# Sweep layer of a four-layer block: line buffers and PSUM sums with the image index innermost

## The diff under test

The six carries, the buffers `both`, `even_part`, `known`, `old` and `new`, and the views of the PSUM banks are laid out [place, image] where they were [image, place]. A tap's moving data, a window of 32 of 36 places of eight images, was eight pieces of 32 elements and is one piece of 256. `state` keeps its layout: ScalarE's copies now permute the indices, with a step of eight elements in `old` and `new`. The sums of the odd convolution have 33 places where they had 34 (its first tap is computed for 264 columns in place of 272). The number of instructions is the same.

```diff
@@ -2207,12 +2207,12 @@
-            mem.sbuf(name, [C, B, WIDE], FP32R) for name in ("even_hi", "even_lo", "odd_hi", "odd_lo", "both_hi", "both_lo"))
-        both = mem.sbuf("both", [C, B, N])
-        even_part = mem.sbuf("even_part", [C, B, N])
-        known = mem.sbuf("known", [C, B, N])
-        old = mem.sbuf("old", [C, 2, B, N])
-        new = mem.sbuf("new", [C, 2, B, N])
+            mem.sbuf(name, [C, WIDE, B], FP32R) for name in ("even_hi", "even_lo", "odd_hi", "odd_lo", "both_hi", "both_lo"))
+        both = mem.sbuf("both", [C, N, B])
+        even_part = mem.sbuf("even_part", [C, N, B])
+        known = mem.sbuf("known", [C, N, B])
+        old = mem.sbuf("old", [C, 2, N, B])
+        new = mem.sbuf("new", [C, 2, N, B])
@@ -2225,8 +2225,8 @@
-        as_lines = lambda ap, n: ap[:, 0:B * n].rearrange("c (b n) -> c b n", b=B)
-        p_even, p_odd, p_both = as_lines(conv_even, N), as_lines(conv_odd, EDGE + N), as_lines(conv_both, N)
+        as_lines = lambda ap, n: ap[:, 0:B * n].rearrange("c (n b) -> c n b", b=B)
+        p_even, p_odd, p_both = as_lines(conv_even, N), as_lines(conv_odd, 1 + N), as_lines(conv_both, N)
@@ -2273,13 +2273,21 @@
+        def by_place(ap):
+            return ap.rearrange("c b n -> c n b")
+        def by_image(ap):
+            return ap.rearrange("c n b -> c b n")
...
-            return ap[:, :, EDGE:EDGE + N]
+            return ap[:, EDGE:EDGE + N, :]
@@ -2354,12 +2362,12 @@
-                        last = pe.matmul(target[:, :, first:first + count], matrix(s, part, kind, j), moving[:, :, at:at + count],
+                        last = pe.matmul(target[:, first:first + count, :], matrix(s, part, kind, j), moving[:, at:at + count, :],
...
-            shifted = [(1, 0, N + EDGE, 1), (2, 0, N, 2), (0, EDGE, N, EDGE), (-1, EDGE, N, EDGE - 1)]
+            shifted = [(1, 0, N + 1, EDGE), (2, 0, N, EDGE + 1), (0, 1, N, EDGE), (-1, 1, N, EDGE - 1)]
@@ -2402,22 +2410,22 @@
-                act.activation(old[:, 0, :, :], line(s, place(s, j), 0), ACT.Copy).then_inc(even_in, 1)
+                act.activation(by_image(old[:, 0, :, :]), line(s, place(s, j), 0), ACT.Copy).then_inc(even_in, 1)
...
-                act.activation(old[:, 1, :, :], line(s, place(s, j), 1), ACT.Copy).then_inc(odd_in, 1)
+                act.activation(by_image(old[:, 1, :, :]), line(s, place(s, j), 1), ACT.Copy).then_inc(odd_in, 1)
...
-                act.activation(line(s, place(s, j), 0), new[:, 0, :, :], ACT.Copy).then_inc(even_out, 1)
+                act.activation(line(s, place(s, j), 0), by_image(new[:, 0, :, :]), ACT.Copy).then_inc(even_out, 1)
...
-                act.activation(line(s, place(s, j), 1), new[:, 1, :, :], ACT.Copy).then_inc(odd_out, 1)
+                act.activation(line(s, place(s, j), 1), by_image(new[:, 1, :, :]), ACT.Copy).then_inc(odd_out, 1)
@@ -2499,11 +2507,11 @@
-            remainders(line(0, 0, 0), line(0, 0, 1), 1)
+            remainders(by_place(line(0, 0, 0)), by_place(line(0, 0, 1)), 1)
...
-            remainders(line(2, 0, 0), line(2, 0, 1), CARRIES[2] + 1)
+            remainders(by_place(line(2, 0, 0)), by_place(line(2, 0, 1)), CARRIES[2] + 1)
@@ -2525,8 +2533,8 @@
-                dve.tensor_scalar(carry[:, :, :].rearrange("c b x -> c (b x)"), zero, 0.0, None, ALU.mult).then_inc(edges_zero, 1)
-            dve.tensor_scalar(known[:, :, :].rearrange("c b x -> c (b x)"), zero[:, 0:B * N], 0.0, None, ALU.mult).then_inc(known_ready, 1)
+                dve.tensor_scalar(carry[:, :, :].rearrange("c x b -> c (x b)"), zero, 0.0, None, ALU.mult).then_inc(edges_zero, 1)
+            dve.tensor_scalar(known[:, :, :].rearrange("c x b -> c (x b)"), zero[:, 0:B * N], 0.0, None, ALU.mult).then_inc(known_ready, 1)
@@ -2556,7 +2564,7 @@
-                dve.tensor_tensor(new_even, p_odd[:, :, 1:1 + N], even_part[:, :, :], ALU.add).then_inc(even_summed, 1)
+                dve.tensor_tensor(new_even, p_odd[:, 0:N, :], even_part[:, :, :], ALU.add).then_inc(even_summed, 1)
@@ -2564,7 +2572,7 @@
-                dve.tensor_tensor(known[:, :, :], p_odd[:, :, EDGE:EDGE + N], even_part[:, :, :], ALU.add).then_inc(known_ready, 1)
+                dve.tensor_tensor(known[:, :, :], p_odd[:, 1:1 + N, :], even_part[:, :, :], ALU.add).then_inc(known_ready, 1)
@@ -2578,8 +2586,8 @@
-            split_even(line(0, 0, 0))
-            split_odd(line(0, 0, 0), line(0, 0, 1), 1)
+            split_even(by_place(line(0, 0, 0)))
+            split_odd(by_place(line(0, 0, 0)), by_place(line(0, 0, 1)), 1)
@@ -2588,8 +2596,8 @@
-            split_even(line(2, 0, 0))
-            split_odd(line(2, 0, 0), line(2, 0, 1), CARRIES[2] + 1)
+            split_even(by_place(line(2, 0, 0)))
+            split_odd(by_place(line(2, 0, 0)), by_place(line(2, 0, 1)), CARRIES[2] + 1)
```

## The program it belongs to

```python
def conv1d(x, w):
    return jax.lax.conv_general_dilated(x, w, window_strides=(1,), padding=[(PAD, PAD)], dimension_numbers=('NCH', 'OIH', 'NCH'))

def sweep_fwd(seq, w):
    def step(carry, row):
        new = row + jax.nn.relu(conv1d(carry, w))
        return (new, new)
    _, out = jax.lax.scan(step, seq[0], seq[1:])
    return jnp.concatenate([seq[:1], out], axis=0)
...
rows = jnp.transpose(x, (2, 0, 1, 3))
rows = sweep_fwd(rows, wd)
rows = sweep_bwd(rows, wu)
x = jnp.transpose(rows, (1, 2, 0, 3))
cols = jnp.transpose(x, (3, 0, 1, 2))
cols = sweep_fwd(cols, wr)
cols = sweep_bwd(cols, wl)
```

## Where the time went without the edit

| | |
|---|---|
| median of 3 runs | 5874.34 us (5872.79 to 5879.55) |
| profiled execution, its own time | 5873.65 us |
| its span in the profile | 5871.9 us |
| mean granted TensorE clock | 0.907 |
| TensorE busy, whole span | 4826.6 us (82%) |
| VectorE / ScalarE / GpSimd busy, whole span | 4095.5 / 3137.9 / 2837.5 us |
| last layer's steps | about 4510 to 5855 us of the span |
| TensorE busy, 5150 to 5300 us | 150.00 of 150.00 us, granted clock 1.00 |
| VectorE / ScalarE / GpSimd busy, 5150 to 5300 us | 82.79 / 92.01 / 55.84 us |

### Profiler output for the unedited kernel

One profiled execution on the slowest core, in us unless ns is written; L12 is line 12 of the kernel. 1 busy time (PEld: TensorE's weight loads), 2 busy tenths in 40 slices (PEclk: granted clock), 3 DMA queues, 4 the chain that ended last, 5 costly groups with the idle time before them and its releaser, 6 DMA issues. The chain is left out here.

```text
span 5871.9 us, 127208 instructions
## 1 busy us (share of the span) xinstructions
PE 4826.6 (82%) x46150; PEld 3795.6 (65%) x46150; DVE 4095.5 (70%) x7785; ACT 3137.9 (53%) x5832; POOL 2837.5 (48%) x2148
## 2 busy tenths in 40 slices
PE   2887878787878787842876875999997999999996
PEld 1655555555656565622544543777777999999996
DVE  5767777776767777767987956999984555555554
ACT  1666666565656566641433424666653544456664
POOL 1535454453535454432543524888882333333364
PEclk9888989898988898965988987999998999999998
DMA  4000000000000000022433421011103000000357
GB/s 146 16 31 16 31 16 31 16 25 22 21 26 17 26 20 16 16 70 91 133 124 102 134 70 53 35 46 41 43 32 134 0 0 0 0 0 0 29 49 151
DMA packets 359128, 268.74 MB, mean 46 GB/s; under 512 B 289440, under 2 KB 290720, under 8 KB 352544
## 3 DMA queue, kind: packets, MB, share of 16 engines
q1 hardware_dynamic: 355264, 258.30, 15.4%
q10 hardware_dynamic: 3424, 4.59, 0.2%
HBM read 156.27 MB, written 67.11 MB: 38 GB/s over the span
## 5 line engine op out<-in xcount | busy, mean ns | idle before, releaser
L527 POOL TENSOR_TENSOR l_probs<-l_probs,l_inv 128x1024 f32<-128x1024 f32 x256 | 492.5, 1929 | 570.3 <-DVE l_inv L937 569.8
L1967 POOL TENSOR_TENSOR l_sum<-l_sum,l_prod 128x1024 f32<-128x1024 f32 x224 | 538.6, 2405 | 111.3 <-ACT l_prod L2064 92.8
L2147 DVE SCALAR_TENSOR_TENSOR l_acc<-l_xpad,l_w,l_acc 128x1024 f32<-128x1024 f32 x448 | 574.5, 1289 | 14.8 <-ACT l_acc L2048 1.3
L606 PEld LDWEIGHTS l_upper<-l_rows_T,l_hats 128*64 128x64 f32 x16384 | 516.1, 142 | 86.8 <-issue 85.0
L773 ACT ACTIVATE l_probs<-l_probs,l_shift 128x256 f32<-128x256 f32 x1024 | 506.9, 496 | 103.6 <-DVE l_shift L922 102.0
L606 PE MATMUL l_upper<-l_rows_T,l_hats 128*64 128x64 f32 x16384 | 551.4, 227 | 0.2 <-issue 0.2
L513 POOL TENSOR_TENSOR l_hats<-l_table,l_place 128x256 f32<-128x256 f32 x256 | 180.4, 705 | 765.4 <-PE l_upper L606 393.2
L590 PE MATMUL l_lower<-l_hats,l_rpe 32*128 32x256 f32 x4096 | 316.1, 425 | 262.6 <-issue 119.7
L517 POOL TENSOR_TENSOR l_hats<-l_table,l_place 128x1024 f32<-128x1024 f32 x256 | 498.7, 1948 | 0.0
L898 DVE TENSOR_SCALAR l_hats<-l_hats 128x1280 f32<-128x1280 f32 x256 | 373.2, 1458 | 168.7 <-ACT l_hats L751 168.5
L2559 DVE TENSOR_TENSOR l_sums_ps<-l_conv_odd,l_even_part 128x256 f32<-128x256 f32 x250 | 108.1, 432 | 453.4 <-PE l_conv_odd L2357 405.5
(11 more groups left out here) (325 smaller groups left out, 11891.6 us busy)
## 6 DMA issues: line engine op xcount, KB each, us to landing
l_xleft<-l_xt SPq DMA_DIRECT2D x64, 283.5 KB
l_xright<-l_xt SPq DMA_DIRECT2D x64, 283.5 KB
stat_xs<-in_x SPq DMA_DIRECT2D x8, 2048.0 KB, 23.0
l_hats<-in_x SPq DMA_DIRECT2D x8, 2048.0 KB, 7.7
l_xraw<-in_x SPq DMA_DIRECT2D x8, 2048.0 KB, 8.8
after_layer<-l_xraw SPq DMA_DIRECT2D x64, 256.0 KB, 2.0
l_xblk<-after_layer SPq DMA_DIRECT2D x32, 512.0 KB, 5.0
l_xsum<-after_layer SPq DMA_DIRECT2D x32, 512.0 KB, 5.6
```

The lines of the kernel that those rows point to most:

```text
L527: pool.tensor_tensor(part, part, inv[:, u, cols].rearrange("c (j o) -> c j o", o=1).to_broadcast([C, 4, KEYS]), ALU.mult).then_inc(scaled_ ...
L606: last = pe.matmul(bank[4 + half][64 * s:64 * s + 64, n * UNITS:(n + 1) * UNITS], xhat(ky)[:, k * W:(k + 1) * W], rows_T[:, ky % 2, k, 64 ...
L1967: pool.tensor_tensor(part33(blk), part33(blk), rows(prod33[:, j % PRODUCTS, :]), ALU.add).then_inc(added33, 1)
L2147: last = dve.scalar_tensor_tensor(acc, src, tap, acc, op0=ALU.mult, op1=ALU.add)
```

## Expected

The prediction took TensorE's matmuls to bound the sweep. It forecast 5868 us, from 2.5 us saved by fewer columns and a small part of the 22 us for pieces, with a range of 5795 to 5882 us.

## Timing with the edit

The edit saved 1.7% of the run time.

The kernel after takes 5774.15 us (median of 4 runs, 5774.0 to 5774.4), the kernel before in the same runs 5874.9 us. The ratio is 0.983 (95% interval 0.981 to 0.985): faster by 101 us. The 5868 us that were forecast, and the range down to 5795, were too high.

What follows compares the result with a forecast made beforehand.

Steps and rivals of the forecast that it cites:

- TensorE is the bound of the sweep: Sweep step of 5.36 us: TensorE runs 42 matmuls without a gap, the carry ready 0.38 us early; only matmul cost counts.
- A matmul took 22.4 ns more than its columns at 2.4 GHz: Sweep matmuls: 20.3 ns of it fixed, as in the layer before; pieces explain at most 2.1 ns, about 22 us.
- The largest chance, 0.50: Whole kernel: time within 0.2% of the kernel before, chance 0.50, against 0.42 faster and 0.08 slower.
- The fast rival: Sweep matmuls: the 20.3 ns grow with columns, pieces cost 12.4 ns, worth 130 us, 5742 us; no chance of its own.
- 24 columns less per step, 2.5 us: Odd sums of each step: 24 columns surely go, 10 ns per step, 2.5 us in all.
- ScalarE's strided copies stay hidden: ScalarE's four copies per step, 0.67 us each in column sweeps, engine busy 3.5 us: 0.2 us more on each stays hidden.
- the slow rival: Column sweeps: strided copies double to 1.34 us, ScalarE needs 6.15 us per step, about 99 us more, 5973 us; slower: 0.08.
- VectorE's instructions keep their length: VectorE in the sweep: its instructions keep their element counts; no change in time was given.

## Looking back

### Why the prediction was wrong

The main cause of the measured 101 us: at its full clock TensorE is held up by the 16-byte lines of SBUF (four float32 elements) that its moving data touches. Before, the 32 places of a carry began eight bytes into a line, so an unshifted tap of 256 columns touched 72 lines; with the images innermost it touches 64. A step had 2928 lines and has 2646, and took 5.36 us and takes 4.90, 1.6 ns per line saved. With the old layout and only the start of each piece moved, by eight bytes, so that four of a step's 14 taps touched eight lines per piece and not nine (and one ten), the kernel took 5840.3 us. With the new layout cut into 32 pieces of whole lines it took 5774.1 us, no more than in one piece; with half of these pieces lying across one line more, 6019.2 us; with one piece moved by eight bytes, 5790.4 us. In the Trainium skill, the page "SBUF — State Buffer", section "Specifications (TRN2)", gives lines of 16 bytes, a penalty for each crossing to a new line, and full bandwidth from two hits per line on. These runs agree on the lines and put 1.6 to 1.9 ns on one more of them. They do not bear out the last point: with half of the pieces of eight elements across one line more, every line still had two or four elements read from it, and a step took 5.93 us instead of 4.89.

- **TensorE is the bound of the sweep, and only the cost of one matmul can move the time: right.** In 200 us without a gap it ran 1717 matmuls instead of 1569, at the same clock. It does not hold for 24 steps of the first sweep, of which the fifth point tells.
- **A matmul took 22.4 ns more than its columns at 2.4 GHz; of these a plain one was to keep 20.3, since one of 512 columns in the layer before does, and the change could save 2.1: wrong, and this is the step that failed.** It took the 20.3 ns for a fixed cost. They grow with the columns: widened to 500 columns in the mean, the sweep's matmuls had a rest of 18.0 ns, at their own 252 columns one of 11.7. So 10.7 ns, not 2.1, were at stake in each of 42 x 250 matmuls, 112 us instead of 22. The two instructions compared differed in size by a factor of two, and nothing in the rows said that the cost was fixed. The largest chance, 0.50, went to no change of over 0.2%.
- **The fast rival, a rest that grows with the columns, 130 us: nearly right.** It had 10.0 ns for the plain rest where 11.7 were measured, named pieces where lines were the cause, and had every step gain alike. It was given a time outside the range although the rows did not speak against it.
- **24 columns less per step, 2.5 us: right in kind and too small to matter.**
- **ScalarE's strided copies stay hidden: right, as far as the runs show.** They grew by 0.06 us in the column sweeps and by 0.26 to 0.29 us in the row sweeps (433 to 707 ns), whose rows the prediction did not read; they never doubled to 1.34 us, as the slow rival had it. What the prediction missed is another chain. In 24 steps of the first sweep ScalarE also normalizes, 1.23 us, before it copies the even sums that VectorE waits for. In these steps the next carry was ready 5.21 us after a step's start before and 5.24 after, and TensorE now waits for it: they went from 5.36 to 5.30 us only (the last of each eight stayed at 5.62 to 5.65). With the old layout started on a line, so with short copies, they took 5.27 to 5.33 us too. So the 0.03 us by which the chain differs is all that the longer copies can have cost, under 1 us in 24 steps. With the normalization spread over twice the steps the kernel took 5765.9 us, so this chain held back 8 us of the gain.
- **VectorE's instructions keep their length: right** (295 ns for a high part before and after). With the strided accesses in the instructions that make the carries instead of ScalarE's copies, a high part took up to 466 ns and the kernel 5839.7 us.
- **The writes to PSUM.** The prediction did not name them. With 32 pieces in every write the kernel took 5773.5 us, so they are no part of the gain. The Trainium skill's page "Advanced Engine Details and Errata", section "PSUM Cachelines", says that any non-contiguous pattern slows matmuls significantly, and then that every two consecutive elements should be contiguous. Pieces of eight elements with gaps between them keep to the second sentence, and against the first they did not slow the matmuls here.

The sum as measured: sweeps 2 to 4 gave 83.5 us, the first sweep 18.3 us (26.6 less the 8.3 that the normalizing steps held back), 101.8 us in all.

### What to carry to other kernels

Count the 16-byte lines under a matmul's moving data, not its pieces: start each piece on a line, or put a dimension whose length is a multiple of four float32 elements innermost, so that every shifted window starts on one. When a strided access must go somewhere, put it on the engine with slack. When the limiting engine gets faster, look in every stage, in the one with extra work first, how far the next chain is behind it: where that is less than the gain, the gain ends there. Before a leftover is called fixed, look for the same instruction at another size.

### What the runs showed of the hardware that was not expected

**At half clock the extra lines are free.** The first matmuls of the sweep run at a granted clock of 0.50 (1.2 GHz). The kernel before and then after, timeline and window:

```profile
4470.32 2.49 PE L2357 MATMUL l_conv_even<-l_even_hi,l_taps 128*128 128x256 f32 x10 [11.89 <-DVE l_even_hi L2544]
4472.61 1.27 PE L2357 MATMUL l_conv_even<-l_even_lo,l_taps 128*128 128x256 f32 x5
...
4470.00:4474.00 4.00, 3.68 (x17) 3.68 (x18) 0.80 (x3) 0.89 (x3) 2.32 (x3) 0.50 1.04 426
```

```profile
4472.96 2.49 PE L2365 MATMUL l_conv_even<-l_even_hi,l_taps 128*128 128x256 f32 x10 [12.02 <-DVE l_even_hi L2552]
4475.24 1.27 PE L2365 MATMUL l_conv_even<-l_even_lo,l_taps 128*128 128x256 f32 x5
...
4472.00:4476.00 4.00, 3.04 (x14) 3.04 (x15) 1.89 (x3) 1.48 (x3) 2.78 (x3) 0.50 1.03 422
```

Ten matmuls take 2.29 and 2.28 us. Inside a pass, matmuls of 256 columns start mostly 213 to 214 ns apart in both kernels, and also with 80 lines (the 32 pieces of which half lay across one line more): 256 columns at 1.2 GHz and nothing more. Matmuls of 504 columns at this clock start 420 ns apart, again their columns alone. So both the lines and the growing rest belong to the full clock, as if moving data arrived at a pace of its own, one line in about 1.77 ns (an estimate, from the two widths at the full clock), where four columns take 1.67 ns at 2.4 GHz and 3.33 ns at 1.2 GHz. The runs do not show what sets that pace.

**With shorter matmuls the clock stayed low.** With all taps but the first of each pass at 128 columns, TensorE was busy 100.00 of 100.00 us, yet the granted clock stayed at 0.50 through all four sweeps, where it rose to 1.00 in the kernel after. Inside a pass one such matmul took 107 ns, its columns at 1.2 GHz, and the others 213 ns, as long as one of 256 columns at that clock; what held them, and the clock, is not shown.

**GpSimd is slower on aligned carries.** Its remainder of 256 elements took 649 ns before, 745 ns after, 739 ns with the old layout started on a line, and 639 ns with the new layout started in the middle of one:

```profile
L2497 POOL TENSOR_TENSOR l_even_lo<-l_new,l_even_hi 128x256 fp32r<-128x256 f32 x80 | 51.1, 639 | 120.3 <-DVE l_even_hi L2554 120.3
```

So with contiguous access the start of the carries decides, not their order. TensorE does not wait for it here; why it is so was not tried.
